# Score products of rounded parts, and softmax sums divided out in the output stage

## The chip, the core and the metric

The kernel runs on one core of one Trainium2 chip. The metric is device time of one execution, in microseconds (us). Engines: PE is TensorE, DVE is VectorE, ACT is ScalarE, POOL is GpSimd, SP is SyncE, which here only issues DMAs.

## The reference

A layer of attention with a paged key and value cache (32 sequences, 32 new tokens each, 512 cached positions, 32 query heads on 8 key heads, head size 128), then a small conditional mix. What matters, cut:

```python
q = rope(rmsnorm(x @ Wq.T)); k = rope(rmsnorm(x @ Wk.T)); v = x @ Wv.T
k_all = concatenate([k_cache[block_table], k]); v_all = concatenate([v_cache[block_table], v])
scores = where(valid, q @ k_all.T / sqrt(128), -1e30)      # 544 keys
o = softmax(scores) @ v_all
x = x + o @ Wo.T
x = x + einsum('bct,bcd->bdt', x, weights[condition])
```

## The kernel before

Three stages follow each other, each a block that all engines enter and leave together. `project` makes q, k and v (products of rounded parts: each fp32 operand is split into a high part rounded to fp32r and a low part, the difference, and hi x hi, hi x lo and lo x hi are added up). `attend` does the attention, `finish` the output projection and the mix.

`attend` runs over 256 units: 32 sequences (batches) of 8 key heads. A unit has 128 query rows (4 query heads of 32 tokens) and 544 keys. For each unit PE makes scores with plain fp32 products straight from the loaded tiles `q_raw` and `k_raw` (L705 to L710), into one of two PSUM buffers; DVE adds the mask and takes the row maximum (L861) and turns it into a bias (L873); ACT takes the exponential with its row sum (L769); DVE takes the reciprocal of the sum (L869); POOL multiplies the exponentials by it (L813, `pn`); PE transposes `pn` in four blocks (L719), ACT copies that to SBUF (L757), and PE multiplies it with the values (L738). Every second unit the 32 new keys of two units are transposed (L725), every fourth the new values of four units are multiplied in (L745), and ACT writes four units' outputs out (L785 to L788).

Each engine has a list of its own in program order, written as a software pipeline. In PE's round u stand the products of unit u, the transposes of u-3 and the value products of u-4; in DVE's the maximum of u-2 and the reciprocal of u-3; in ACT's the copy of u-3 and the exponential of u; in POOL's the gathers for unit u-6 and the normalization of u-4. Counting semaphores order the engines: `s_done` after the products, `max_done`, `bias_done`, `exp_done`, `rec_done`, `pn_done`, `pt_done` and `pt_evac` for the transposes and their copy, `pv_done` and `fpv_done` for the value products. PE waits with the products of u for the maximum of u-2, since there are two PSUM buffers.

SP loads, for each batch, the queries, the new keys (twice) and 16 pages of keys, as soon as the products of the batch two before are done (L687), then new values, and stores outputs (L670) in that order; it goes round once in 8 units. POOL gathers the cached values, four gathers a batch (L177). `key` buffers and value buffers hold two batches each.

`finish` takes 32 heads in turn. For each, DVE splits the weights and the outputs into high and low parts (L959 to L964), and PE makes 8 tiles of three products of 512 columns (L984 to L986). Two key heads' outputs stay in SBUF (`o_raw`), those of the other six are loaded back from DRAM, 2 MB with 1 MB of weights for four heads at a time (L918, L919). DVE may split a head when PE has ended the head two before. Head 0 is split at the end of `attend` (L842 to L882).

## Time and profile before

| | |
|---|---|
| median of 3 runs | 1171.1 us (1170.88 to 1171.35) |
| profiled execution | 1171.02 us, of which the span of the program's instructions is 1168.9 us |
| busy in the span | PE 97%, DVE 54%, ACT 56%, POOL 49% |
| stages in the span | project to 330 us, attend to 983 us, finish to the end |

Busy times are of the profiled execution; where a row gives all engines, their order is PE, PE weight loads, DVE, ACT, POOL. A group of instructions is named by its line, engine and operation, then what it writes and reads; "x4" on a timeline merges neighbours of a kind. Ends of matmuls are modelled, so the distance between two starts says what one costs. What stands in brackets at a row's end is the time the engine sat idle before it and what ended that.

### The profile page before, as it was taken

The page shows a single profiled execution, that of the slowest core. Times are in us where ns is not written, and L with a number is a line of the kernel's source. Part 1 is how long each engine was busy: PE and PEld are TensorE (multiplying, and loading weights), DVE is VectorE, ACT ScalarE, POOL GpSimd, SP SyncE. Part 2 cuts the span into 40 slices and gives each one's busy share as a digit, 9 for nine tenths or more (in the row PEclk, how much of TensorE's full clock was granted, in tenths as well). Part 3 has the DMA queues.
Part 4 walks back from the last instruction along what each step waited for, and adds up shares of the span by engine and source line. Part 5 has one row for each costly group of instructions (what it writes and reads, how often), then busy time and mean ns, then how long its engine had stood idle before and what let it go on. Part 6 is the DMA issues. An engine that isn't in the chain of part 4 may idle for free. (4 is left out here: it accounts for less than half of the span.)

```text
span 1168.9 us, 25261 instructions
## 1 busy us (share of the span) xinstructions
PE 1138.0 (97%) x6608; PEld 958.7 (82%) x6608; DVE 631.3 (54%) x1635; ACT 652.7 (56%) x1433; POOL 576.2 (49%) x663
## 2 busy tenths in 40 slices
PE   7988999999979999999999999999999999999998
PEld 5866788888858888888888888888888887888885
DVE  6299998888853343434444444344443444554555
ACT  4344555555557777777777777777777774000000
POOL 0178899889945555545555555545555551000000
PEclk9999999999989999999999999999999999999999
DMA  6555333442268888787879788887879763463421
GB/s 236 203 175 171 109 118 117 148 130 82 90 201 282 267 285 278 266 279 261 289 249 305 251 282 269 272 280 264 283 261 299 247 221 100 135 188 113 135 80 72
DMA packets 202167, 242.36 MB, mean 207 GB/s; under 512 B 18835, under 2 KB 166803, under 8 KB 200724
## 3 DMA queue, kind: packets, MB, share of 16 engines
q1 hardware_dynamic: 182162, 174.70, 46.9%
q0 software_dynamic: 18432, 67.12, 16.8%
q10 hardware_dynamic: 1538, 0.13, 0.1%
q8 instruction: 15, 0.25, 0.1%
q14 instruction: 20, 0.16, 0.0%
HBM read 202.04 MB, written 39.85 MB: 207 GB/s over the span
## 5 line engine op out<-in xcount | busy, mean ns | idle before, releaser
L861 DVE CUSTOM_DVE_ANT_0 prob<-scores,mask 128x544 f32<-128x544 f32 x256 | 185.5, 725 | 362.1 <-PE scores L708 356.6
L813 POOL TENSOR_SCALAR pn<-prob,rtotal 128x544 f32<-128x544 f32 x256 | 190.9, 746 | 232.1 <-DVE rtotal L869 201.1
L708 PE MATMUL scores<-k_raw,q_raw 128*128 128x288 f32 (+1 forms) x1024 | 279.9, 397 | 4.7 <-DVE top_s L861 2.6
L738 PE MATMUL outT<-pT,v_raw 128*128 128x128 f32 x2048 | 270.3, 275 | 0.0
L738 PEld LDWEIGHTS outT<-pT,v_raw 128*128 128x128 f32 x2048 | 248.8, 192 | 0.0
L769 ACT ACTIVATE prob<-prob,nbias,q_scale 128x544 f32<-128x544 f32 x256 | 215.3, 841 | 48.3 <-DVE nbias L873 44.4
L708 PEld LDWEIGHTS scores<-k_raw,q_raw 128*128 128x128 f32 x1024 | 181.8, 193 | 63.0 <-issue 32.1
L757 ACT COPY pT<-probsT 128x512 f32<-128x512 f32 x256 | 150.2, 587 | 113.8 <-PE probsT L719 103.4
L177 POOL DMA_INDIRECT v_raw<-in_v_c,row_now x128 | 140.3, 1096 | 38.4 <-issue 25.5
L477 POOL TENSOR_TENSOR o_raw<-o_raw,v_raw 128x256 f32<-128x256 f32 x160 | 142.3, 909 | 27.4 <-ACT o_raw L436 26.9
L719 PE MATMUL probsT<-ident,pn 128*128 128x128 f32 x1024 | 153.9, 273 | 0.0
L394 PE MATMUL QP<-w_hi,x_hi 128*128 128x512 f32 x368 | 150.9, 410 | 1.0 <-DVE w_lo L554 1.0
L719 PEld LDWEIGHTS probsT<-ident,pn 128*128 128x128 f32 x1024 | 127.9, 141 | 26.4 <-issue 0.9
L396 PE MATMUL QP<-w_hi,x_lo 128*128 128x512 f32 x368 | 144.5, 393 | 0.0
L395 PE MATMUL QP<-w_lo,x_hi 128*128 128x512 f32 x368 | 143.5, 390 | 0.0
L433 ACT ACTIVATE o_raw<-QP 128x512 f32<-128x512 f32 x80 | 47.9, 599 | 121.2 <-PE QP L396 121.2
L396 PEld LDWEIGHTS QP<-w_hi,x_lo 128*128 128x128 f32 x368 | 69.0, 188 | 15.6
L394 PEld LDWEIGHTS QP<-w_hi,x_hi 128*128 128x128 f32 x368 | 69.2, 188 | 13.7 <-issue 0.8
L395 PEld LDWEIGHTS QP<-w_lo,x_hi 128*128 128x128 f32 x368 | 69.5, 189 | 12.2
L485 POOL TENSOR_TENSOR q_rs<-ms,minus_half 128x4 f32 (+1 forms) x64 | 74.5, 1164 | 5.7 <-DVE ms L564 5.3
L765 ACT COPY pT_fresh<-freshT 32x128 f32<-32x128 f32 x256 | 65.0, 254 | 3.1
L745 PE MATMUL outT<-pT_fresh,v_fresh 128*128 128x512 f32 x128 | 65.5, 594 | 0.0
(98 smaller groups left out, 1412.6 us busy)
## 6 DMA issues: line engine op xcount, KB each, us to landing
k_raw<-in_kT SPq DMA_DIRECT2D x512, 128.0 KB
kq_fresh<-o_raw SPq DMA_DIRECT2D x80, 256.0 KB, 2.3
q_raw<-kq_fresh SPq DMA_DIRECT2D x32, 512.0 KB, 4.5
...
o_raw<-heads_out SPq DMA_DIRECT2D x6, 2048.0 KB, 9.5
wo_raw<-in_w_all SPq DMA_DIRECT2D x11, 1024.0 KB, 5.5
...
wo_raw<-in_woT SPq DMA_DIRECT2D x8, 1024.0 KB, 11.6
```

What stands on the lines that cost most here:

```text
L177: nc.gpsimd.indirect_dma_start(sh.v_raw[:, par, c, :], None, v_c, bass.IndirectOffsetOnAxis(sh.row_now[:, par, c:c + 1], 0), bounds_check= ...
L394: nc.tensor.matmul(bank[:, :], x_hi[:, k, cols], w_hi[:, slot, k, :], start=(k == 0), stop=False)
L395: nc.tensor.matmul(bank[:, :], x_hi[:, k, cols], w_lo[:, slot, k, :], start=False, stop=False)
L396: mm = nc.tensor.matmul(bank[:, :], x_lo[:, k, cols], w_hi[:, slot, k, :], start=False, stop=(k == KC - 1))
L477: tt = nc.gpsimd.tensor_tensor(o[:, :, a:a + 64], r[:, :, c:c + 64], rope_s[:, qk, tile:tile + 1, a:a + 64].to_broadcast([P, 4, 64]), ALU. ...
L708: mm = nc.tensor.matmul(out[:, at * PSIZE:(at + many) * PSIZE], q_raw[:, par, h * P:(h + 1) * P], k_raw[:, par, first + at:first + at + ma ...
L719: tr = nc.tensor.transpose(TPa[:, c * P:(c + 1) * P], pn[:, v.slot(NS), at + c * P:at + (c + 1) * P], ident[:, :])
L738: mm = nc.tensor.matmul(out, v_raw[:, par, c, hd], pT[:, w.slot(2), c * P:(c + 1) * P], start=(c == 0 and w.slot(GROUP) == 0), stop=False, ...
L757: nc.scalar.copy(pT[:, v.slot(2), :], TPa[:, :]).then_inc(pt_evac, 1)
L769: nc.scalar.activation(prob[:, u.slot(NS), :], prob[:, u.slot(NS), :], ACT.Exp, bias=nbias[:, u.slot(NS):u.slot(NS) + 1], scale=q_scale[:, ...
L813: nc.gpsimd.tensor_scalar(pn[:, v.slot(NS), :], prob[:, v.slot(NS), :], rtotal[:, v.slot(NS):v.slot(NS) + 1], 1.0, ALU.mult, ALU.mult).the ...
L861: nc.vector.tensor_tensor_reduce(prob[:, p4, :], scores(v.slot(2)), mask[:, places(h).start * S:places(h).start * S + KEYS], 1.0, -3e38, A ...
```

## The change

Products. The scores are made from rounded parts, as the other two stages make theirs: POOL rounds a unit's 544 keys (`k_hi`) and, once for four units, four units' queries (`q_hi`); DVE subtracts them from the fp32 values (`k_lo`, `q_lo`); PE makes two halves of 272 columns, three products each, in place of two fp32 products of 288 and 256 columns. `k_hi` and `k_lo` have two buffers, so POOL waits for the products of u-2. SP may load new keys when the parts of the old ones are made.

Softmax. POOL's normalization, its tile `pn` and DVE's reciprocal in every unit go. PE transposes the exponentials themselves (`prob`, now 8 buffers deep). The row sums of all units stay in `total`; at the end of `attend` PE transposes them by key head (`turn_sums`, once for the first key head before the last units, for the other seven behind the last), DVE takes the reciprocals, SP writes them to DRAM (`r_f`) and reads them back broadcast over all partitions into the spent key buffers, 2 MB for four heads. In `finish` DVE multiplies each head's outputs by them before it splits them; for head 0 this stands at the end of `attend`.

Order. ACT's copy and output work move up by one round (u-2 and u-3), POOL's gathers to lag 5 at heads 1, 2, 3 and 4.

With `EVERY = 1` each unit is rounded. The diff, cut:

```diff
 GROUP = 4
+EVERY = 1
 TOK = B * S
 TILES = TOK // P
...
 LO_AT = (2, 4, 5, 6)
-GATHER_LAG = 6
-GATHER_AT = (1, 3, 5, 6)
+GATHER_LAG = 5
+GATHER_AT = (1, 2, 3, 4)
...
         self.w_lo = self.sb("wo_lo_even", [P, HID], F32R)
+        self.r_rows = self.sb("r_rows", [S, HK * P])
+        self.rows_sent = self.sem("r_rows_sent")
+        self.r_first, self.r_in = self.sem("r_first"), [self.sem("r_in0"), self.sem("r_in1")]
...
+def spread(sums, hk, first, many):
+    return sums[hk, first:first + many].rearrange("r b s -> (r b s)").partition_broadcast(P).rearrange("p (r t) -> p r t", r=many)
+def sums_buffer(sh, par):
+    return sh.k_raw[:, par, :, :].rearrange("p a c -> p (a c)")[:, 0:R * TOK].rearrange("p (r t) -> p r t", r=R)
...
-        NS = 4
+        NS = 8
...
+        q_hi = sb("q_hi", [P, 2, GROUP // EVERY, P], F32R)
+        q_lo = sb("q_lo", [P, 2, GROUP // EVERY, P], F32R)
...
         prob = sb("prob", [P, NS, KEYS])
-        pn = sb("pn", [P, NS, KEYS])
         top_s = sb("top_s", [P, NS])
         nbias = sb("nbias", [P, NS])
-        total = sb("total", [P, NS])
-        rtotal = sb("rtotal", [P, NS])
+        total = sb("total", [P, UNITS])
         pT = sb("pT", [P, 2, CACHED])
...
+        def part_slot(u):
+            return (u.j // EVERY) % 2
+        def head_keys(par, h):
+            return k_raw[:, par, places(h), h * PSIZE:(h + 1) * PSIZE]
+        def split_out(buf, u):
+            return buf[:, part_slot(u), :].rearrange("p (n c) -> p n c", c=PSIZE)
+        def group_queries(par, h):
+            return q_raw[:, par, h * P:(h + GROUP) * P].rearrange("p (e c) -> p e c", c=P)[:, EVERY - 1:GROUP:EVERY, :]
...
-                    wait(sp, s_done, before(1))
+                    wait(sp, qlo_done, before(GROUP))
+                    wait(sp, klo_done, before(EVERY))
...
                     load_fresh(nc, sh, kq_f, par, b)
                     load_pages(par, page)
                     wait(sp, fpv_done, before(GROUP))
                     load_fresh_v(nc, sh, v_f, par, b)
                     store(par, trip * 2 + (par - 2), before(GROUP))
-            for par in range(2):
-                store(par, B - 2 + par, (UNITS + (par - 1) * HK) // GROUP)
+            rows = late.r_rows[:, :].rearrange("b (k r s) -> b k r s", r=R, s=S)
+            sp.wait_ge(rec_done, 1)
+            sp.dma_start(r_f[0].rearrange("r b s -> b r s"), rows[:, 0]).then_inc(late.rows_sent, 16)
+            store(0, B - 2, (UNITS - HK) // GROUP)
+            sp.wait_ge(late.rows_sent, 16)
+            sp.wait_ge(klo_done, UNITS // EVERY - HK // EVERY)
+            sp.wait_ge(s_done, UNITS - HK)
+            r_even = sums_buffer(sh, 0)
+            sp.dma_start(r_even[:, 0:1, :], spread(r_f, 0, 0, 1)).then_inc(late.r_first, 16)
+            sp.dma_start(r_even[:, 1:, :], spread(r_f, 0, 1, R - 1)).then_inc(late.r_in[0], 16)
+            sp.wait_ge(rec_done, 3)
+            sp.dma_start(r_f[1:].rearrange("k r b s -> b k r s"), rows[:, 1:]).then_inc(late.rows_sent, 16)
+            store(1, B - 1, UNITS // GROUP)
         @block.tensor
         def _(pe):
+            def turn_sums(out, heads):
+                for i, hk in enumerate(heads):
+                    tr = nc.tensor.transpose(out[:, i * P:(i + 1) * P], total[:, hk:UNITS:HK], ident[:, :])
+                return tr
             def step(u):
                 if u.within(UNITS):
                     par, h = (u.j // HK) % 2, u.j % HK
-                    if h == 0:
+                    if rounded(u):
+                        wait(pe, klo_done, splits(u, 1))
...
-                        wait(pe, q_in[par], trips(u) * 16)
+                    if u.slot(GROUP) == 0:
+                        wait(pe, qlo_done, groups(u, 1))
                     wait(pe, max_done, u.n(-1))
-                    first, cols = places(h).start, slice(h * PSIZE, (h + 1) * PSIZE)
-                    out = scores(u.slot(2))
-                    for at, many in ((0, FIRST), (FIRST, NPG - FIRST)):
-                        mm = nc.tensor.matmul(out[:, at * PSIZE:(at + many) * PSIZE], q_raw[:, par, h * P:(h + 1) * P],
-                                              k_raw[:, par, first + at:first + at + many, cols], start=True, stop=True)
+                    if rounded(u):
+                        qh, ql = (t[:, groups_slot(u), u.slot(GROUP) // EVERY, :] for t in (q_hi, q_lo))
+                        for half in range(2):
+                            ks = slice(half * HALF, (half + 1) * HALF)
+                            kh, kl = k_hi[:, part_slot(u), ks], k_lo[:, part_slot(u), ks]
+                            out = SP_[u.slot(2)][:, half, 0:HALF]
+                            nc.tensor.matmul(out, qh, kh, start=True, stop=False)
+                            nc.tensor.matmul(out, qh, kl, start=False, stop=False)
+                            mm = nc.tensor.matmul(out, ql, kh, start=False, stop=True)
...
                     mm.then_inc(s_done, 1)
                 v = u.back(3)
                 if v.within(UNITS):
-                    wait(pe, pn_done, v.n(1))
+                    wait(pe, exp_done, v.n(1))
                     if v.slot(2) == 1:
                         wait(pe, fresh_evac, pairs(v))
                     wait(pe, pt_evac, v.n())
+                    if v.static() and v.n() == UNITS - HK + 1:
+                        pe.wait_ge(rec_done, 1)
                     at = v.slot(2) * S
                     for c in range(4):
-                        tr = nc.tensor.transpose(TPa[:, c * P:(c + 1) * P], pn[:, v.slot(NS), at + c * P:at + (c + 1) * P], ident[:, :])
+                        tr = nc.tensor.transpose(TPa[:, c * P:(c + 1) * P], prob[:, v.slot(NS), at + c * P:at + (c + 1) * P], ident[:, :])
                     tr.then_inc(pt_done, 1)
...
+                    if v.static() and v.n() == UNITS - HK:
+                        wait(pe, fresh_evac, pairs(v))
+                        turn_sums(TPf[0:S, P:2 * P], range(1)).then_inc(rt_done, 1)
+                    if v.static() and v.n() == UNITS - 1:
+                        turn_sums(SP_[0][0:S, 0, :], range(1, 5)).then_inc(rt_done, 1)
+                        turn_sums(SP_[0][0:S, 1, 0:3 * P], range(5, HK)).then_inc(rt_done, 1)
...
-            run(pe, step, 4)
+            run(pe, step, 4, straight_end=True)
...
-                v = u.back(3)
+                v = u.back(2)
                 if v.within(UNITS):
                     wait(act, pt_done, v.n(1))
...
                     nc.scalar.activation(prob[:, u.slot(NS), :], prob[:, u.slot(NS), :], ACT.Exp,
                                          bias=nbias[:, u.slot(NS):u.slot(NS) + 1], scale=q_scale[:, bass.ds(u.n(), 1)],
-                                         accum_out=total[:, u.slot(NS):u.slot(NS) + 1]).then_inc(exp_done, 1)
...
-            run(act, step, 4)
+            run(act, step, 3)
...
+            def round_queries(g):
+                par, h = (g.j // HK) % 2, g.j % HK
+                landed = [(q_in[par], trips(g) * 16)] if h == 0 else []
+                waits(pool, pool_passed, landed + [(s_done, g.n(-GROUP))])
+                nc.gpsimd.tensor_scalar(q_hi[:, groups_slot(g), :, :], group_queries(par, h), 1.0, 1.0, ALU.mult, ALU.mult).then_inc(qhi_done, 1)
             def step(u):
+                if u.static() and u.n() == 0:
+                    round_queries(u)
+                if u.within(UNITS) and rounded(u):
+                    par, h = (u.j // HK) % 2, u.j % HK
+                    landed = [(k_in[par], trips(u) * (16 * PLACES))] if h == EVERY - 1 else []
+                    waits(pool, pool_passed, landed + [(s_done, u.n(-2 * EVERY + 1))])
+                    nc.gpsimd.tensor_scalar(split_out(k_hi, u), head_keys(par, h), 1.0, 1.0, ALU.mult, ALU.mult).then_inc(khi_done, 1)
+                g = u.back(-2)
+                if g.slot(GROUP) == 0 and g.within(UNITS):
+                    round_queries(g)
                 x = u.back(GATHER_LAG)
                 if x.within(UNITS - HK) and x.j % HK in (0,) + GATHER_AT:
...
-                v = u.back(4)
-                if v.within(UNITS):
-                    spent = [(ft_done, pairs(v, -1))] if v.slot(2) == 0 else []
-                    waits(pool, pool_passed, [(rec_done, v.n(1)), (pt_done, v.n(-3))] + spent)
-                    nc.gpsimd.tensor_scalar(pn[:, v.slot(NS), :], prob[:, v.slot(NS), :], rtotal[:, v.slot(NS):v.slot(NS) + 1], 1.0,
-                                            ALU.mult, ALU.mult).then_inc(pn_done, 1)
-            run(pool, step, 4, straight_end=True)
+            run(pool, step, GATHER_LAG, straight_end=True)
...
+            def split_queries(g):
+                par, h, gs = (g.j // HK) % 2, g.j % HK, groups_slot(g)
+                wait(dve, qhi_done, groups(g, 1))
+                nc.vector.tensor_tensor(q_lo[:, gs, :, :], group_queries(par, h), q_hi[:, gs, :, :].bitcast(F32), ALU.subtract).then_inc(qlo_done, 1)
...
                     move_scales()
-                if u.static() and u.n() == UNITS + 2:
+                if u.static() and u.n() == UNITS:
                     split_first_weight()
+                if u.static() and u.n() == UNITS - 2:
+                    dve.wait_ge(rt_done, 1)
+                    nc.vector.reciprocal(late.r_rows[:, 0:P], TPf[0:S, P:2 * P]).then_inc(rec_done, 1)
                 v = u.back(2)
...
                                                 ALU.is_ge, ALU.mult).then_inc(mask_done, 1)
                     masked = [(mask_done, batch(v) + 1)] if h == 0 else []
-                    waits(dve, dve_passed, masked + [(s_done, v.n(1)), (pn_done, v.n(-3))])
-                    nc.vector.tensor_tensor_reduce(prob[:, p4, :], scores(v.slot(2)),
-                                                   mask[:, places(h).start * S:places(h).start * S + KEYS], 1.0, -3e38, ALU.add, ALU.max,
+                    spent = [(ft_done, pairs(v, -3))] if v.slot(2) == 0 else []
+                    waits(dve, dve_passed, masked + [(s_done, v.n(1)), (pt_done, v.n(-7))] + spent)
+                    nc.vector.tensor_tensor_reduce(halves(prob[:, p4, :]), scores(v),
+                                                   halves(mask[:, places(h).start * S:places(h).start * S + KEYS]), 1.0, -3e38, ALU.add, ALU.max,
                                                    accum_out=top_s[:, p4:p4 + 1]).then_inc(max_done, 1)
-                w = u.back(3)
-                if w.within(UNITS):
-                    p4 = w.slot(NS)
-                    wait(dve, exp_done, w.n(1))
-                    wait(dve, pn_done, w.n(-3))
-                    nc.vector.reciprocal(rtotal[:, p4:p4 + 1], total[:, p4:p4 + 1]).then_inc(rec_done, 1)
                 if v.within(UNITS):
                     p4 = v.slot(NS)
                     wait(dve, max_done, v.n(1))
                     nc.vector.tensor_tensor(nbias[:, p4:p4 + 1], top_s[:, p4:p4 + 1], sh.q_nscale[:, bass.ds(v.n(), 1)], ALU.mult).then_inc(bias_done, 1)
-            run(dve, step, 3)
+                if u.within(UNITS) and u.slot(GROUP) == 0:
+                    split_queries(u)
+                if u.within(UNITS) and rounded(u):
+                    par, h = (u.j // HK) % 2, u.j % HK
+                    wait(dve, khi_done, splits(u, 1))
+                    nc.vector.tensor_tensor(split_out(k_lo, u), head_keys(par, h), split_out(k_hi, u).bitcast(F32), ALU.subtract).then_inc(klo_done, 1)
+            run(dve, step, 2, straight_end=True)
+            dve.wait_ge(rt_done, 3)
+            nc.vector.reciprocal(late.r_rows[:, P:5 * P], SP_[0][0:S, 0, :]).then_inc(rec_done, 1)
+            nc.vector.reciprocal(late.r_rows[:, 5 * P:], SP_[0][0:S, 1, 0:3 * P]).then_inc(rec_done, 1)
             dve.wait_ge(o_evac, UNITS // GROUP - 1)
+            dve.wait_ge(late.r_first, 16)
             o_src = sh.o_raw[:, 0, :, 0:S]
-            o_hi, o_lo = (t.rearrange("p (b s) -> p b s", s=S) for t in (late.o_hi, late.o_lo))
+            o_hi, o_lo, r_now = (t.rearrange("p (b s) -> p b s", s=S) for t in (late.o_hi, late.o_lo, sums_buffer(sh, 0)[:, 0, :]))
+            nc.vector.tensor_tensor(o_src, o_src, r_now, ALU.mult).then_inc(first_split, 1)
+            dve.wait_ge(first_split, 3)
             nc.vector.tensor_copy(o_hi, o_src).then_inc(first_split, 1)
-            dve.wait_ge(first_split, 3)
+            dve.wait_ge(first_split, 4)
             nc.vector.tensor_tensor(o_lo, o_src, o_hi.bitcast(F32), ALU.subtract)
...
                 sp.dma_start(w_raw[:, par, :, :], woT[bass.ds(g, 1)].rearrange("o r p n -> p (o r) n")).then_inc(w_in[par], 16)
+                src = r_f[bass.ds(g, 1)].rearrange("o r b s -> (o r b s)").partition_broadcast(P).rearrange("p (r t) -> p r t", r=R)
+                sp.dma_start(r_buf[par][:, :, :], src).then_inc(r_in[par], 16)
+            sp.wait_ge(late.rows_sent, 32)
...
+            sp.dma_start(r_buf[1][:, :, :], spread(r_f, 1, 0, R)).then_inc(r_in[1], 16)
             sp.dma_start(x_sb[:, :, :], x_tok.rearrange("(t p) n -> p t n", p=P)).then_inc(x_in, 16)
...
+                if u.static() and u.n() == 1:
+                    wait(dve, r_in[0], 16)
                 wait(dve, tile_done, u.n(-1) * TILES)
                 src = o_raw[:, par, :, r * S:(r + 1) * S]
-                hi, lo = (t[p2].rearrange("p (b s) -> p b s", s=S) for t in (o_hi, o_lo))
+                hi, lo, now = (t.rearrange("p (b s) -> p b s", s=S) for t in (o_hi[p2], o_lo[p2], r_buf[par][:, r, :]))
+                nc.vector.tensor_tensor(src, src, now, ALU.mult).then_inc(norm_done, 1)
                 nc.vector.tensor_copy(w_hi[p2][:, :], w_raw[:, par, r, :]).then_inc(whi_done, 1)
+                wait(dve, norm_done, u.n())
                 nc.vector.tensor_copy(hi, src).then_inc(ohi_done, 1)
                 wait(dve, whi_done, u.n())
                 nc.vector.tensor_tensor(w_lo[p2][:, :], w_raw[:, par, r, :], w_hi[p2][:, :].bitcast(F32), ALU.subtract)
...
```

## Rows read from the trace of the kernel before

**Rows 1.** Stages: stretch, length, busy us (count) per engine, clock, DMA share, GB/s.

```profile
330.00:345.00 15.00, 11.99 (x50) 9.32 (x51) 10.21 (x41) 7.69 (x16) 5.15 (x7) 0.76 0.60 192
345.00:978.00 633.00, 633.00 (x4279) 551.40 (x4278) 259.54 (x1040) 475.18 (x1102) 328.46 (x405) 1.00 0.80 265
```

**Rows 2.** Timeline of PE, four units: start, length, engine, line, operation.

```profile
639.90 1.08 PE L708 MATMUL scores<-k_raw,q_raw 128*128 128x288 f32 x4
640.82 0.60 PE L719 MATMUL probsT<-ident,pn 128*128 128x128 f32 x4
...
649.97 1.08 PE L708 MATMUL scores<-k_raw,q_raw 128*128 128x288 f32 x4
```

**Rows 3.** Waits, 400 to 900 us: total us, times, longest.

```profile
DVE prob L861 <- PE scores L708: 280.9, 196, 2.1
```

**Rows 4.** Timeline of PE in the output stage: first and last of sixteen.

```profile
1099.61 0.39 PE L984 MATMUL Y<-wo_hi_odd,o_hi_odd 128*128 128x512 f32 x1
...
1103.01 0.39 PE L984 MATMUL Y<-wo_hi_even,o_hi_even 128*128 128x512 f32 x1
```

**Rows 5.** Page, costliest groups: count | busy us, mean ns | idle before, releaser.

```profile
L861 DVE CUSTOM_DVE_ANT_0 prob<-scores,mask 128x544 f32<-128x544 f32 x256 | 185.5, 725 | 362.1 <-PE scores L708 356.6
L813 POOL TENSOR_SCALAR pn<-prob,rtotal 128x544 f32<-128x544 f32 x256 | 190.9, 746 | 232.1 <-DVE rtotal L869 201.1
L177 POOL DMA_INDIRECT v_raw<-in_v_c,row_now x128 | 140.3, 1096 | 38.4 <-issue 25.5
L477 POOL TENSOR_TENSOR o_raw<-o_raw,v_raw 128x256 f32<-128x256 f32 x160 | 142.3, 909 | 27.4 <-ACT o_raw L436 26.9
```

**Rows 6.** Groups by form, 985 to 1150 us, columns as in rows 5.

```profile
L964 DVE TENSOR_TENSOR o_lo_odd<-o_raw,o_hi_odd 128x1024 fp32r<-128x1024 f32 x16 | 19.5, 1219 | 0.0
L962 DVE TENSOR_TENSOR wo_lo_odd<-wo_raw,wo_hi_odd 128x512 fp32r<-128x512 f32 x16 | 11.0, 686 | 0.0
L960 DVE CAST o_hi_odd<-o_raw 128x1024 fp32r<-128x1024 f32 x16 | 11.0, 685 | 0.0
L959 DVE CAST wo_hi_odd<-wo_raw 128x512 fp32r<-128x512 f32 x15 | 6.4, 427 | 40.0 <-PE Y L986 40.0
```

**Rows 7.** Groups by form, 400 to 900 us, columns as in rows 5.

```profile
L873 DVE TENSOR_TENSOR nbias<-top_s,q_nscale 128x1 f32<-128x1 f32 x199 | 31.8, 160 | 12.3
L856 DVE TENSOR_SCALAR mask<-key,seq_f 128x512 f32<-128x512 f32 x25 | 12.2, 487 | 0.0
```

**Rows 8.** Timeline of SP's queue, one batch.

```profile
572.24 8.73 SPq L666 DMA_DIRECT2D k_raw<-in_kT  x16
...
590.79 0.34 SPq L188 DMA_DIRECT2D q_raw<-kq_fresh  x1
```

**Rows 9.** DMA issues, whole run: count, KB each, median us to landing.

```profile
q_raw<-kq_fresh SPq DMA_DIRECT2D x32, 512.0 KB, 4.5
o_raw<-heads_out SPq DMA_DIRECT2D x6, 2048.0 KB, 9.5
wo_raw<-in_woT SPq DMA_DIRECT2D x8, 1024.0 KB, 11.6
```

**Rows 10.** Timeline, start of the attention stage.

```profile
330.39 3.69 PE L708 MATMUL scores<-k_raw,q_raw 128*128 128x288 f32 x8 [2.06 <-PEq L213]
...
331.32 3.52 DVE L833 TENSOR_SCALAR q_scale<-q_rs 32x64 f32<-32x64 f32 x16
...
340.76 1.08 PE L708 MATMUL scores<-k_raw,q_raw 128*128 128x288 f32 x4
```

**Rows 11.** Timeline, end of the attention stage.

```profile
981.82 0.59 ACT L788 COPY o_out<-outT 128x512 f32<-128x512 f32 x1 [1.63 <-PE outT L745]
...
983.21 0.47 PE L984 MATMUL Y<-wo_hi_even,o_hi_even 128*128 128x512 f32 x1 [1.43 <-PEq L588]
```

**Rows 12.** Timeline, two instructions side by side near 975 us.

```profile
974.66 0.81 POOL L813 TENSOR_SCALAR pn<-prob,rtotal 128x544 f32<-128x544 f32 x1 [1.64 <-DVE rtotal L869]
...
974.92 1.09 DVE L844 TENSOR_TENSOR wo_lo_even<-wo_raw,wo_hi_even 128x512 fp32r<-128x512 f32 x1
```

46 lines of the change are left out of this document (35 added, 11 removed).

## The prediction

> **What bounds the kernel now.** I read the busy shares by stage first [rows 1]. The attention stage (345 to 978 us) is more than half of the time, and in it PE is busy for all of its 633 us, DVE for 41%, ACT for 75%, POOL for 52%; the DMA engines are busy for 0.80. A busy PE may still be waiting inside, so I read its timeline next [rows 2]: products of a unit start at 639.90, the transposes behind them at 640.82, and after four units the same place is reached at 649.97. That is 10.07 us for four units, 2.518 each, and 0.92 of each unit is products. Last I read who waits [rows 3]: DVE's largest wait in 500 us is for PE's products, and no wait of PE for another engine stands in that view. So TensorE's own instruction stream sets this stage, and what shortens it is worth its full length until another engine's work per unit exceeds the new one. The sum below is made against the profiled execution, 1171.0 us (span 1168.9 and 2.1 around it); the median of the runs, 1171.1, is the same to 0.01%.
>
> **Products.** Today a unit's two fp32 products run as four instructions of 288 or 256 columns in 0.92 us, so 0.230 for 272 columns: two clocks a column at 2.4 GHz (0.2267) and 0.003. The change runs six products of rounded parts, 272 columns each. Rounded products stand in the output stage with 512 columns: fifteen of them from 1099.61 to 1103.01 [rows 4], 0.2267 each, one clock a column (0.2133) and 0.0133. For 272 columns that gives 0.1133 + 0.0133 = 0.127 if the extra belongs to the instruction, 0.1205 if it grows with the columns, 0.117 if it shrinks to the 0.003 of the fp32 row. I take 0.127: an extra that belongs to the instruction is the plainest reading of a row with one size, and it is the dearer. Six take 0.760, so a unit falls by 0.160 to 2.358; over the 252 units behind the start (counted below) **-40.3 us**. The ends give -49.6 and -55.4.
>
> By the Trainium skill (TensorE: Matmul & The Clock Gate, Back-to-back issue gap) a warm product takes N/2.4 + 2.5 ns, an estimate of 116 ns for 272 columns, and the sum would be near 1121. The row above differs: 0.2267 for 512 columns against the 0.216 of that formula, so I keep to the row.
>
> **Splitting keys and queries.** POOL loses the normalization, 0.746 [rows 5], and gains a rounding of the same 544 elements. Its source is strided and its output rounded, which no row of POOL shows: below it is that normalization when undisturbed, 0.72 at most, and no gain is in it, since the count of elements is the same; above, two-input POOL work at 0.909 for 256 elements, so 1.93 for 544 [rows 5]. I take 0.72, since it is the same operation with one input. Once in four units 512 query elements are rounded, 0.68. With two gathers in four units (1.096 and some 0.2 of issue) POOL has 4 x 0.72 + 0.68 + 2.6 = 6.2 of 9.43 us: free until a rounding takes 1.54. DVE loses a reciprocal (0.16) and gains k_lo, by the two-input row 0.686 x 544/512 = 0.73 [rows 6], and q_lo, 0.69 in four units. Per unit: maximum and accumulator 0.81, bias 0.16, k_lo 0.73, q_lo 0.17, mask 0.49/8 = 0.06 [rows 5, 7], gaps 0.1, together 2.03 of 2.358. Both are hidden behind PE, at nothing. If that cover went, POOL's work would cost what it has over 9.43 and DVE's what it has over 2.358.
>
> **The added waits.** PE now waits for k_lo before each product; behind that wait stand the transposes and outputs of older units, so all of PE. The chain: products of u-2 end, DVE takes its maximum and bias (0.4 to the start, 0.97), POOL rounds unit u meanwhile (0.72), DVE makes k_lo (0.73, with q_lo 1.42). That is 2.1 to 2.8 us. PE has 2 x 2.36 - 0.76 = 3.95 between the two, so 1.1 are spare even with the queries, and nothing is paid. DVE waits for POOL's rounding with the next maximum behind it, and ACT's exponential behind that; since the transposes of a unit come three PE rounds after its products, that too has over 2 us. POOL waits for the products of u-2 with the gathers behind it; a batch's last gather moves from the 12th to the 9th round of POOL's order, so values come earlier than before. ACT keeps its work, 75% of 633 now and 80% of the shorter stage; its copies move one unit earlier in its order, in front of an exponential that is not needed for two rounds.
>
> **Loads.** SP issues pages from 572.24 to 580.97, and the next batch at 590.79 [rows 8]. A queries' load lands 4.5 us after its issue [rows 9], so I put the last page's landing, an estimate, at 586, 15 us after the first issue. The change frees the keys when their parts are made, some 2.7 us before the products end, and needs them some 4 us before the next use. The window of 8 units is 18.9 + 1.6 - 1.3 = 19.2 us: enough by 4. The DMA share rises to 0.80 x 2.518/2.358 = 0.85, still below 1.
>
> **Start.** Before, products of two units run at once (330.39) and DVE's 3.5 us of moving scales lie behind them; the fifth unit's products start at 340.76 [rows 10]. Now POOL must round queries and keys (1.4 behind its first memset) and DVE split both (1.4) before the first product, near 334.5; then come the scales (3.8), k_lo of unit 1, and mask, maximum, bias and split of unit 0 (2.4), and two more units at DVE's 1.7 and 2.4 us. The fifth product starts near 345.3: **+4.5 us** (3 to 7; the clock granted in 330 to 345 was 0.76 [rows 1], and it may stay low for longer).
>
> **End.** PE turns the sums, seven transposes after the last unit, 0.8. DVE then has two reciprocals of 512 and 384 elements, which no row shows at this size: 0.6 each at the rate of the maximum (0.725 for 544 [rows 5]); a gain is excluded, since the work is new; above I allow five times that, 3 each. The multiplication of 1024 elements (1.22 as the two-input row of that size [rows 6]), the copy (0.69) and the difference (1.22) follow. Before, the last PV ended and ACT copied (981.82), and the output stage began at 983.21 [rows 11] with head 0 split long ago. Now DVE ends some 2 us later than ACT: with the turning **+2.9 us** (2 to 8). The first row of sums goes through DRAM 20 us earlier, so its two transfers, at under 5 us each as [rows 9], are hidden; SP's stores behind those waits have nothing behind them but the end. PE's one wait for the first reciprocal, before the transposes of unit 249, holds it for some tenths at most, DVE being two rounds ahead.
>
> **Output stage.** DVE gains 1.22 for each head. It waits 2.67 of a head's 5.44 us (24 products) for PE [rows 6] and works 2.77: 4.0 fits, nothing. The loads gain 2 MB of sums to 3 MB. Two of these are there 9.5 us after issue, the third at 11.6 [rows 9]; 5 MB take some 19, and the window is four heads, 21.8. Nothing, and without that cover 2 us for each of six loads more.
>
> **Sum.** 1171.0 - 40.3 + 4.5 + 2.9 = **1138.1 us**.
>
> **Rivals.** (a) The rounded product costs 0.117 to 0.1205: 1171.0 - 49.6 + 7.4 = 1129 to 1123. For: the extra of the fp32 row. Against: the 512-column row. 0.15.
>
> (b) DVE and POOL get in each other's way, mildly. A two-input DVE instruction of 512 elements took 1.09 beside POOL's normalization, and that one 0.81 [rows 12]; alone they take 0.69 and 0.72. Blocked, k_lo costs up to 0.4 more in most units, and DVE at 2.39 to 2.45 becomes the bound: 9 to 24 us given back, 1147 to 1162. Against: POOL's rounding starts with DVE's maximum, which has one input in SBUF, and is over before k_lo. 0.13.
>
> (c) The same, but every bias, k_lo and q_lo waits for a whole POOL instruction (0.72, and 0.17 for the queries): DVE has 2.03 + 0.89 = 2.92 a unit, and 256 x (2.92 - 2.518) + 7 makes 1281. It binds from 0.33 of blocking a unit, and is slower than before from 0.46; a rounding of over 1.67 on POOL would do the same by itself. For: the rows of (b) show that one of two waits for the other, and the change puts both engines on two-input work and roundings for every unit. Against: their work together is 0.72 + 0.73 + 0.16 + 0.34 = 1.95 of 2.358, so even one after the other it fits. 0.10, at 1175 to 1280.
>
> By the Trainium skill (SBUF — State Buffer, Who interferes with whom) a DVE instruction with two SBUF inputs and a GpSimd instruction that reads SBUF exclude each other, and the later waits for the whole of the first. The row of 1.09 agrees; by that rule alone, with an order as unlucky as in (c), the time is (c)'s.
>
> (d) The gain is eaten: landings late by 1 us in each of the 32 batches, or the sums' loads slower than other loads by 5 us in each of six: within 0.2% of before. 0.02.
>
> **How the numbers follow.** Forecast 0.60 (own range 1130 to 1147, from the bounds of start and end and a product between 0.121 and 0.127), (a) 0.15, (b) 0.13, (c) 0.10, (d) 0.02. Faster by over 0.2% (about what a measurement of this kernel can tell from no change) are the forecast, (a) and (b): 0.88; slower is (c), 0.10. The range reaches to (a)'s bound with the short start, 1120, and through (b) to 1165; outside lie (c), (d) and little else.
>
> **What would show it.** Products of a unit to its transposes in 0.76 us; four units in 9.43; PE still without a wait; k_lo at 0.73 and the POOL rounding at 0.72; fifth product near 345; output stage at 32 heads of 5.44. Wrong would be: PE waiting for DVE's k_lo each unit, k_lo or the bias at a mean much above these, or a rounded product far from 0.127.

## The result, and the profile after

| | before | after |
|---|---|---|
| median of the runs, us | 1171.2 | 1156.2 |
| ratio, 95% interval | | 0.987, 0.9855 to 0.9889 |
| profiled run; its span | 1171.0; 1168.9 | 1156.3; 1154.0 |

The change gives 15 us where the prediction had 33. It is faster, and inside the range, but more than half of the forecast gain is missing. Six marks on PE's timeline divide the difference. The units are counted by the first of their four transposes; "last fresh" is the start of the second of the two products with the new values that close the attention (a row of the profile merges the two and gives the first's start).

| stretch on PE | before | after | change | predicted |
|---|---|---|---|---|
| to the transposes of unit 0 | 340.2 | 344.7 | +4.5 | +4.5 |
| to those of unit 251 | 630.7 | 602.2 | -28.5 | -40.3 |
| to the last fresh product | 10.3 | 11.5 | +1.2 | +0.8 (the turning) |
| to the first product of the output stage | 2.0 | 7.1 | +5.1 | +2.1 |
| its head 0 | 5.6 | 8.3 | +2.8 | 0 |
| the other 31 heads and the end | 180.2 | 180.2 | 0.0 | 0 |

So two things are to be explained: 11.8 us too little gained in the units, and 6.2 too much lost at the end (0.4, 3.0 and 2.8). First the busy shares by stage in the trace of after (columns as in [rows 1]):

```profile
345.00:955.00 610.00, 602.71 (x4820) 568.33 (x4819) 483.66 (x1108) 470.29 (x1112) 425.39 (x468) 1.00 0.84 279
955.00:965.00 10.00, 4.00 (x30) 3.16 (x29) 8.54 (x5) 1.68 (x4) 0.00 (x0) 0.81 0.17 43
965.00:972.00 7.00, 6.47 (x16) 5.15 (x17) 4.12 (x6) 0.00 (x0) 0.95 (x1) 0.54 0.82 312
```

PE, which was busy in all of 633 us, now idles for 7 us in 610 (ends of products are modelled, so a busy PE can hide part of a wait); DVE is at 79% in place of 41%. In the next row PE is busy 4 us in 10, and in the last it runs at a granted clock of 0.54. The waits of after between 400 and 900 us (total, times, longest) name what the first 7 us wait for, where [rows 3] had no wait of PE:

```profile
PEld scores L778 <- DVE k_lo L978: 7.8, 13, 0.7
PE scores L778 <- DVE k_lo L978: 5.6, 14, 0.5
```

From unit to unit, the transposes of after stand in a steady pattern of 9.41 us for four units, with products 0.125 apart:

```profile
639.12 0.60 PE L798 MATMUL probsT<-ident,prob 128*128 128x128 f32 x4
...
640.93 0.29 PE L778 MATMUL scores<-k_hi,q_hi 128*128 128x272 f32 x1
641.05 0.29 PE L779 MATMUL scores<-k_lo,q_hi 128*128 128x272 f32 x1
...
648.53 0.60 PE L798 MATMUL probsT<-ident,prob 128*128 128x128 f32 x4
```

But once in every 16 units, always behind the seventh of them, one step is 0.68 longer. It happens 14 times in regular order (the first is 0.56), and a few times in the last 28 units, together 11.7 us. The first step of the stage is some 0.5 shorter than the pattern, so the units stand 11.3 over it. One such place, on the timelines of POOL, DVE and PE:

```profile
624.76 1.55 POOL L181 DMA_INDIRECT v_raw<-in_v_c,row_now  x1 [0.17 <-issue]
626.34 0.68 POOL L895 TENSOR_SCALAR k_hi<-k_raw 128x544 fp32r<-128x544 f32 x1
626.96 0.64 POOL L886 TENSOR_SCALAR q_hi<-q_raw 128x512 fp32r<-128x512 f32 x1
627.55 0.65 POOL L895 TENSOR_SCALAR k_hi<-k_raw 128x544 fp32r<-128x544 f32 x1
...
627.05 1.73 DVE L978 TENSOR_TENSOR k_lo<-k_raw,k_hi 128x544 fp32r<-128x544 f32 x1
...
627.38 1.06 PE L823 MATMUL outT<-pT,v_raw 128*128 128x128 f32 x8
628.84 0.39 PE L778 MATMUL scores<-k_hi,q_hi 128*128 128x272 f32 x1 [0.40 <-DVE k_lo L978]
```

POOL has just made four gathers in four rounds and is late. Its three roundings stand back to back. k_lo starts beside the second and takes 1.73, which is its own 0.72 and 1.0 more: it ends at 628.78, 0.58 behind the end of the third rounding. PE's products wait for it. The costliest groups show what this does to the means (after; compare [rows 5, 7]):

```profile
L895 POOL TENSOR_SCALAR k_hi<-k_raw 128x544 fp32r<-128x544 f32 x256 | 186.4, 728 | 146.4 <-PE scores L780 142.2
L978 DVE TENSOR_TENSOR k_lo<-k_raw,k_hi 128x544 fp32r<-128x544 f32 x256 | 202.0, 789 | 24.9 <-POOL k_hi L895 23.9
L181 POOL DMA_INDIRECT v_raw<-in_v_c,row_now x128 | 191.8, 1499 | 36.7 <-issue 23.7
L972 DVE TENSOR_TENSOR nbias<-top_s,q_nscale 128x1 f32<-128x1 f32 x256 | 67.7, 264 | 31.9 <-DVE top_s L966 1.1
```

The bias has gone from 0.160 to 0.264, the gather from 1.096 to 1.499. The end of the attention, DVE's timeline and PE's first product of the output stage:

```profile
956.40 3.35 DVE L983 RECIPROCAL r_rows<-scores 32x512 f32<-32x512 f32 x1 [5.61 <-PE scores L759]
959.67 2.48 DVE L984 RECIPROCAL r_rows<-scores 32x384 f32<-32x384 f32 x1
962.08 1.15 DVE L989 TENSOR_TENSOR o_raw<-o_raw,k_raw 128x1024 f32<-128x1024 f32 x1
...
964.00 1.23 DVE L993 TENSOR_TENSOR o_lo_even<-o_raw,o_hi_even 128x1024 fp32r<-128x1024 f32 x1
...
965.53 0.76 PE L1106 MATMUL Y<-wo_hi_even,o_hi_even 128*128 128x512 f32 x1 [6.53 <-PEq L602]
```

Two reciprocals take 5.8 where the sum had 1.2, and PE stands idle for 6.53.

### The profile page after: what moved, and what is told of

Its sections match the earlier page's. It is cut to its first block and busy times, and to the rows that moved or that the text cites. A ratio compares the mean times of both kernels' runs of the same rounds, so it can differ in the third digit from the quotient of the medians.

```text
span 1154.0 us, 26597 instructions
## 1 busy us (share of the span) xinstructions
PE 1106.5 (96%) x7128; PEld 976.0 (85%) x7128; DVE 900.0 (78%) x1734; ACT 642.9 (56%) x1433; POOL 673.4 (58%) x727
## 5 line engine op out<-in xcount | busy, mean ns | idle before, releaser
L895 POOL TENSOR_SCALAR k_hi<-k_raw 128x544 fp32r<-128x544 f32 x256 | 186.4, 728 | 146.4 <-PE scores L780 142.2
L978 DVE TENSOR_TENSOR k_lo<-k_raw,k_hi 128x544 fp32r<-128x544 f32 x256 | 202.0, 789 | 24.9 <-POOL k_hi L895 23.9
L778 PE MATMUL scores<-k_hi,q_hi 128*128 128x272 f32 x512 | 190.3, 372 | 16.6 <-DVE k_lo L978 16.5
L798 PE MATMUL probsT<-ident,prob 128*128 128x128 f32 x1024 | 153.8, 273 | 0.4 <-ACT pT L842 0.4
L780 PE MATMUL scores<-k_hi,q_lo 128*128 128x272 f32 x512 | 148.8, 291 | 0.0
L779 PE MATMUL scores<-k_lo,q_hi 128*128 128x272 f32 x512 | 148.5, 290 | 0.0
L778 PEld LDWEIGHTS scores<-k_hi,q_hi 128*128 128x128 f32 x512 | 98.3, 192 | 36.7 <-DVE k_lo L978 21.1
L798 PEld LDWEIGHTS probsT<-ident,prob 128*128 128x128 f32 x1024 | 121.9, 140 | 1.3 <-issue 1.1
L779 PEld LDWEIGHTS scores<-k_lo,q_hi 128*128 128x128 f32 x512 | 98.6, 193 | 14.6 <-issue 14.6
L780 PEld LDWEIGHTS scores<-k_hi,q_lo 128*128 128x128 f32 x512 | 97.6, 191 | 0.0
```

Of the source, the lines that this page charges most:

```text
L778: nc.tensor.matmul(out, qh, kh, start=True, stop=False)
L779: nc.tensor.matmul(out, qh, kl, start=False, stop=False)
L780: mm = nc.tensor.matmul(out, ql, kh, start=False, stop=True)
L798: tr = nc.tensor.transpose(TPa[:, c * P:(c + 1) * P], prob[:, v.slot(NS), at + c * P:at + (c + 1) * P], ident[:, :])
L895: nc.gpsimd.tensor_scalar(split_out(k_hi, u), head_keys(par, h), 1.0, 1.0, ALU.mult, ALU.mult).then_inc(khi_done, 1)
L978: nc.vector.tensor_tensor(split_out(k_lo, u), head_keys(par, h), split_out(k_hi, u).bitcast(F32), ALU.subtract).then_inc(klo_done, 1)
```

## Experiments: what the stall of 0.68 is

Two theories. A: a two-input VectorE instruction waits while GpSimd works on instructions that read SBUF, and if two stand back to back, for both. B: GpSimd is merely late, and whatever depends on it comes late. The first run takes one of GpSimd's three roundings away.

```
-    pool: nc.gpsimd.tensor_scalar(q_hi[:, groups_slot(g), :, :], group_queries(par, h), 1.0, 1.0, ...)   # round u, g = u + 2
+    act:  nc.scalar.copy(q_hi[:, groups_slot(g), :, :], group_queries(par, h))                          # round u, g = u + 4
```

> ScalarE rounds the queries (one copy of 512 columns per four units, behind the exponential four units ahead) and GpSimd no longer does; all else is the changed kernel. The changed kernel took 1156.2. Theory A (a two-input VectorE instruction that meets two GpSimd instructions back to back waits for both, k_lo of unit 10 of each 16 took 1.73 in place of 0.72, and PE stalls 0.68 each time): one of the pair is gone, so k_lo stays under 1.3, the stall after every 16th unit goes, and the 11 us that the stalls took come back: 1145 to 1147. Rival B (GpSimd is only late, after four gathers in a row of 1.50 each): the round with the gather and the rounding loses 0.62, lateness falls as well, and the time is also 1145 to 1148; this run alone doesn't tell A from B, the next two do. Rival C (the stall has another source, ScalarE or the loads): 1156 or more, as ScalarE gets 0.6 per four units more.

Measured: 1143.6, ratio to before 0.976 (0.9748 to 0.978). The regular stalls are gone, and with them 10.1 of the 11.3 us that the units stood over their pattern; most of the rest of the gain is 0.9 at the start and 1.0 in head 0. As expected, it doesn't tell A from B. The next run gives GpSimd back the time, but not the read:

```
+    pool: nc.gpsimd.memset(fill_q[:, :], 0.0)      # 640 columns, where the queries were rounded
```

> As the run with ScalarE rounding the queries, but GpSimd writes zeros into an unused tile of 640 columns at the place where it rounded the queries (a fill of 1024 columns took 0.95, so some 0.6, as long as the rounding had). It keeps GpSimd as busy and as late as in the changed kernel, but reads nothing. Theory A (VectorE is held while GpSimd reads SBUF): no stall, within 2 us of the run before it, 1145 to 1148, with k_lo at most 1.3. Rival B (GpSimd late): the stalls of 0.68 in every 16 units are there again, 1155 to 1157. A variant of A in which any GpSimd instruction holds VectorE, writing too, would also give 1155 to 1157, but then with k_lo at 1.7 in the stall, where B has k_lo at its 0.72 and k_hi late.

Measured: 1144.0 (0.9746 to 0.9778), no regular stall. The same unit as above, in this run (POOL, then DVE):

```profile
621.73 0.66 POOL L901 TENSOR_SCALAR k_hi<-k_raw 128x544 fp32r<-128x544 f32 x1
622.32 0.64 POOL L904 MEMSET fill_q<- 128x640 f32 x1
622.92 0.73 POOL L901 TENSOR_SCALAR k_hi<-k_raw 128x544 fp32r<-128x544 f32 x1
...
622.42 0.73 DVE L984 TENSOR_TENSOR k_lo<-k_raw,k_hi 128x544 fp32r<-128x544 f32 x1
```

GpSimd is as late as before (its gathers took 1.50 here too) and its three instructions stand as close. But k_lo starts beside the fill and takes 0.73. B alone is out. The last of this set puts a read back, of an unused tile, on which nothing depends:

```
+    pool: nc.gpsimd.tensor_scalar(fill_q[:, 0, :], fill_q[:, 1, :], 1.0, 1.0, ALU.mult, ALU.mult)   # 512 columns
```

> The kernel in which ScalarE rounds the queries, with an idle copy on GpSimd in their place: 512 columns read from one unused tile and written to another, where the run with a fill wrote 640 columns and read nothing. No instruction depends on it. The fill took 1144.0 and had no stall in the 16-unit rhythm. Theory A (a two-input VectorE instruction waits for GpSimd instructions that read SBUF): the stalls of 0.68 come back, k_lo shows instructions of 1.7 and a mean of 0.78, 1154 to 1156. Rival D (the stall came from the chain over q_hi, that is the rounded queries arriving late at VectorE or PE, not from the port): no stall, 1144.

Measured: 1155.4 (0.9844 to 0.9877); the stalls are back, the first of 0.60 and 13 of 0.67 to 0.69:

```profile
626.38 0.62 POOL L906 TENSOR_SCALAR fill_q<-fill_q 128x512 f32<-128x512 f32 x1
626.96 0.64 POOL L903 TENSOR_SCALAR k_hi<-k_raw 128x544 fp32r<-128x544 f32 x1
...
626.45 1.74 DVE L986 TENSOR_TENSOR k_lo<-k_raw,k_hi 128x544 fp32r<-128x544 f32 x1
```

Between this row of 1.74 and the 0.73 above, GpSimd's instruction takes as long (0.62 and 0.64) and stands in the same place; one reads 512 columns and writes them, the other reads nothing and writes 640. A is shown, and the chain over q_hi (rival D) is out. The Trainium skill (SBUF — State Buffer, Who interferes with whom) has this rule: a VectorE instruction with two SBUF inputs contends with a GpSimd instruction that reads SBUF, not with one that only writes. The pair of runs agrees with it, 1.74 against 0.73. Of VectorE's two-port modes the Trainium skill (same section) says that whoever issues first holds the shared ports for the whole instruction and the other blocks. Here VectorE waited for two GpSimd instructions, the second of which began 0.5 after k_lo.

That leaves the question why one unit in 16. GpSimd's lateness was tested by spreading the gathers, with all reads in place:

```
-GATHER_AT = (1, 2, 3, 4)
+GATHER_AT = (1, 3, 4, 6)
```

> The changed kernel with the four gathers of a batch in rounds 1, 3, 4 and 6 of its eight in place of 1, 2, 3 and 4: the same work on GpSimd, but never more than two gathers in a row. Rival B (lateness from four gathers in a row): GpSimd catches up between them, the stall goes, 1145 to 1148. Theory A (instructions back to back): the pair of k_hi and q_hi stands back to back as before, but a third one (k_hi of the next unit) follows at once only where GpSimd is late; the stall of 0.68 should become 0.3 or less, 1146 to 1151. If the stall stays at 0.68, 1156, both are wrong about lateness. If the last gather lands too late, PE waits on values once per eight units and the time goes above 1156.

Measured: 1164.1 (ratio 0.992, 0.9901 to 0.9944), slower than the changed kernel. The stalls behind the seventh unit are gone, but the last gather lands late, in nearly every batch, for 20 us in all, 0.2 to 1.5 a time. Of the value products between 400 and 900 us:

```profile
L823 PE MATMUL outT<-pT,v_raw 128*128 128x128 f32 x1653 | 220.9, 277 | 8.9 <-DMA v_raw<-in_v_c,row_now 8.3
```

So the last one was taken a round back, in pairs with a pause:

```
-GATHER_AT = (1, 2, 3, 4)
+GATHER_AT = (1, 2, 4, 5)
```

> The changed kernel with the four gathers in rounds 1, 2, 4 and 5 of the eight in place of 1, 2, 3 and 4. With 1, 3, 4 and 6 the stall of 0.68 was gone but the last gather landed late (0.3 to 1.5 per eight units, 20 in all). Theory (the stall needs GpSimd late, by gathers in a row, and its two roundings back to back under a k_lo): two gathers and a pause keep it on time, the last lands one round, 2.36, earlier than with 6, in time: 1144.5 to 1147. Rival (the last gather is late still): 1147 to 1156. Rival (two in a row with the rounding of queries are enough for the stall): 1155 to 1157.

Measured: 1145.3 (0.9763 to 0.9795), no regular stall, and one constant is worth 10.9, nearly what taking the queries off GpSimd is worth (12.6). k_lo over the whole run, here and in after (min, median, max in ns):

```profile
L978 DVE TENSOR_TENSOR k_lo<-k_raw,k_hi x256: 708/724/1185, 333.2 to 936.4; 128x544 fp32r<-128x544 f32 x128
```

```profile
L978 DVE TENSOR_TENSOR k_lo<-k_raw,k_hi x256: 708/725/1735, 333.0 to 946.1; 128x544 fp32r<-128x544 f32 x128
```

k_lo is still blocked at times (its mean between 400 and 900 us is 0.779 here, 0.783 in after), but for at most one instruction, and that hides behind PE. The stall needs both: reads, and so much lateness that a third read follows at once.

Why it comes in one batch of two, and not in each, can be read in the trace of after, though no run tried it. These are the batch with the stall above and the one behind it, POOL and DVE together:

```profile
620.97 0.69 DVE L945 TENSOR_TENSOR q_lo<-q_raw,q_hi 128x512 fp32r<-128x512 f32 x1
620.99 1.18 POOL L895 TENSOR_SCALAR k_hi<-k_raw 128x544 fp32r<-128x544 f32 x1
...
640.49 0.67 POOL L895 TENSOR_SCALAR k_hi<-k_raw 128x544 fp32r<-128x544 f32 x1
640.54 0.63 DVE L972 TENSOR_TENSOR nbias<-top_s,q_nscale 128x1 f32<-128x1 f32 x1 [0.15 <-DVE top_s L966]
641.10 0.68 DVE L945 TENSOR_TENSOR q_lo<-q_raw,q_hi 128x512 fp32r<-128x512 f32 x1
...
645.82 0.62 POOL L886 TENSOR_SCALAR q_hi<-q_raw 128x512 fp32r<-128x512 f32 x1
646.81 0.79 POOL L895 TENSOR_SCALAR k_hi<-k_raw 128x544 fp32r<-128x544 f32 x1 [0.36 <-PE scores L780]
```

The waiting goes both ways. In the first batch q_lo is there 0.02 before a rounding between the gathers, and the rounding takes 1.18: GpSimd loses 0.5. In the second the rounding comes first and takes its 0.67. When the three roundings come there, the third has to wait 0.36 for PE, so no two reads meet k_lo. The 1.17 to 1.18 comes back every 16 units.

The last run of this set halves the rounding by the kernel's own setting:

```
-EVERY = 1
+EVERY = 2
```

> The changed kernel with its own setting for rounding every second unit alone; the other half take the unrounded two products as the kernel before did. So one part of the change is half undone. By the trace a rounded unit's products take 0.76 and four units 9.41, an unrounded one's 0.92 and four units 10.07: four units 9.74, 63 times 0.33 is 20.7 more. GpSimd and VectorE have half the rounding to do, so the stalls go (11.3): 1165 to 1167, and the fifth product up to 1 earlier. Rival (the stall has nothing to do with GpSimd's load): 1176 to 1178. Rival (a rounded and an unrounded unit by turns cost PE something, its mode changing): more than 9.8 per four units.

Measured: 1160.8 (ratio 0.991, 0.9897 to 0.993). Four units take 9.746, against 9.74 worked out, and there are no stalls: the price of the products is right on both sides. The time is 4 us under the expectation, of which 2.6 are an earlier unit 0 and 0.6 a faster head 0. The other 1.5 lie in the units, and 1.2 of them in the first step: it is 1.7 shorter than the pattern, as in the kernel before (1.6), where after's is 0.5 shorter.

## Experiments: the end and the start

First the reciprocals; this kernel leaves the inversion out.

```
-    nc.vector.reciprocal(late.r_rows[...], ...)
+    nc.vector.tensor_copy(late.r_rows[...], ...)       # in all three places
```

> The changed kernel with plain copies in place of the three reciprocals of the turned sums; the inversion is left out, so outputs are multiplied by the sums. Theory (the reciprocals of 512 and 384 columns took 3.35 and 2.48 where I took 0.6 each; in the gap PE stands 6.5 and its granted clock falls, so head 0 of the output stage takes 8.33 for 5.44): the two copies take 0.6 and 0.5, the gap between the last fresh product and the output stage falls from 7.55 to about 2.9, and head 0 runs at full clock, 5.4 to 5.8: 1148.5 to 1150. Rival (the clock falls for another reason, the gap without products before it): the gap goes but head 0 stays near 8.3: 1151 to 1152. Rival (the copies of turned sums from PSUM cost as much as reciprocals): 1156.

Measured: 1150.1 (0.9796 to 0.9828), at the upper end of the expected 1148.5 to 1150. The gap falls from 7.1 to 2.55, as expected. Head 0 doesn't come back: 7.2 after 8.3. PE's timeline and the stages around it:

```profile
960.44 0.66 PE L1106 MATMUL Y<-wo_hi_even,o_hi_even 128*128 128x512 f32 x1 [1.96 <-PEq L602]
960.90 0.63 PE L1107 MATMUL Y<-wo_lo_even,o_hi_even 128*128 128x512 f32 x1
...
964.41 0.39 PE L1107 MATMUL Y<-wo_lo_even,o_hi_even 128*128 128x512 f32 x1
```

```profile
958.00:960.00 2.00, 0.48 (x2) 0.00 (x0) 1.93 (x3) 0.58 (x1) 0.00 (x0) 1.00 0.37 62
960.00:964.00 4.00, 3.56 (x9) 2.81 (x10) 3.69 (x6) 0.00 (x0) 0.95 (x1) 0.57 0.97 348
964.00:966.00 2.00, 2.00 (x10) 1.63 (x9) 0.35 (x1) 0.00 (x0) 0.00 (x0) 1.00 0.94 393
```

Nine products run at the lower of TensorE's two levels, 1.2 GHz (0.43 apart, where [rows 4] have 0.227), after an idle of 1.96. In the kernel before the idle was 1.43 [rows 11] and the clock stayed. The reciprocals' part of the theory stands. The other part, head 0 at 5.4 to 5.8, failed: a shorter gap alone didn't bring the clock back, and the 1.1 that head 0 gained is within what it differs by (6.9 to 8.4) in the kernels whose gap is 7.1.

The same with the inversion kept, but made where the sums lie, on 128 partitions, before PE turns them:

```
+    if u.j == 4 and not (u.static() and u.n() == 4):
+        wait(dve, exp_done, u.n(-4))
+        invert(u.n(-4 - TRIP), TRIP)            # reciprocal of total[:, 16 columns], in place
...
-    nc.vector.reciprocal(late.r_rows[:, P:5 * P], SP_[0][0:S, 0, :])
+    nc.vector.tensor_copy(late.r_rows[:, P:5 * P], SP_[0][0:S, 0, :])
```

> The changed kernel, but the sums are inverted where they lie, 16 columns on 128 partitions at a time, once per 16 units and before PE turns them; after the turn they are only copied. The reciprocals of 32x512 and 32x384 took 3.35 and 2.48, some 6.5 ns per element of a partition; by that 16 columns cost 0.1 to 0.2, and all 256 together 1.7 in place of 6.8. Theory (the price goes by the elements of one partition, not by all): the gap falls from 7.1 to 2.5 as with plain copies, the stalls of 0.68 stay, VectorE's extra 0.15 per 16 units costs nothing: 1149 to 1151. Rival (a reciprocal has a large fixed price, 0.9 as its 32x128 form): 17 of them cost VectorE 0.9 each, some PE stalls more, and the time is 1151 to 1160.

Measured: 1149.7 (0.9793 to 0.9826), the gap 2.55 and the stalls unchanged. All 17 reciprocals together:

```profile
L951 DVE RECIPROCAL total<-total (+3 forms) x17 | 4.1, 240 | 3.7 <-ACT prob L856 3.7
```

16 columns take 0.243 and 7 take 0.201: some 5 ns a column and 0.17 fixed, against 6.5 ns a column in the 32x512 form. A column costs no more on 128 partitions than on 32. (The wide forms read PSUM, the narrow ones SBUF; that was not tried apart.) The other way to shorten the chain is its order:

```
-    reciprocals of heads 1 to 7; then multiply, cast, subtract of head 0
+    multiply, cast, subtract of head 0; then reciprocals of heads 1 to 7
```

> The changed kernel with one edit at the end of the attention: VectorE makes head 0 of the output stage (multiply 1.15, cast 0.69, subtract 1.23) before the reciprocals of the other seven heads' sums, and not behind them. VectorE stood 5.6 there before the reciprocals, and the sums of head 0 were on their way long before. Theory (the gap is a chain of VectorE instructions that stand one behind the other, the reciprocals at its middle): the chain shortens by the 3.1 of the three instructions, the gap of 7.1 between the last fresh product and the output stage becomes 4.0, and some of the clock of head 0 comes back: 1151.5 to 1153. Rival (head 0's sums land late, so that the three instructions wait and the reciprocals behind them too): no gain, 1156 to 1157. The clock: a copy in place of the reciprocals left PE idle 1.96 there, and head 0 still took 7.2 where the kernel before had 5.6 after an idle of 1.43; so I expect head 0 at 7 to 8 here, not at 5.5.

Measured: 1153.8 (0.9833 to 0.9866), above the expected 1151.5 to 1153. The three instructions do leave the chain, but the gap falls by 2.0 only, not 3.1:

```profile
953.48 1.23 DVE L990 TENSOR_TENSOR o_lo_even<-o_raw,o_hi_even 128x1024 fp32r<-128x1024 f32 x1
955.60 3.35 DVE L992 RECIPROCAL r_rows<-scores 32x512 f32<-32x512 f32 x1 [0.90 <-PE scores L759]
958.88 2.48 DVE L993 RECIPROCAL r_rows<-scores 32x384 f32<-32x384 f32 x1
962.77 1.23 DVE L1079 TENSOR_TENSOR o_raw<-o_raw,k_raw 128x1024 f32<-128x1024 f32 x1 [1.41 <-PEq L602]
```

DVE is done at 961.36, yet the next stage starts 1.4 later, where after had 0.3: what is late now is, by the order of the code, SP's two issues behind the last reciprocal (the sums' store and the last heads' store). They end at 962.31 in the trace, and the first product stands at 962.76. That is argued from the code and these times, not tried by itself.

At the start, the scales:

```
-    dve: nc.vector.tensor_scalar(qs[...], qr[...], SCALE, None, ALU.mult)        # 16 times
+    act: nc.scalar.activation(qs[...], qr[...], ACT.Copy, scale=SCALE)
```

> The changed kernel, but the 17 small instructions that lay out the scales at the start of the attention run on ScalarE, which stands idle there, and not on VectorE between the first k_lo and the first maximum (4.24). Theory (VectorE's queue sets the start: the second unit's products wait 3.5 for it): the fifth product comes 3.5 to 4.2 earlier than 345.8: 1152 to 1153. Rival (the scales are needed by the first exponential in any case and ScalarE takes as long): ScalarE starts them at 330 and not at 334, so at least 2 come back even at twice the duration: 1154. Rival (something else is late at the start, GpSimd's first roundings of 1.7): less than 1 comes back, 1155.5 to 1156.5.

Measured: 1151.5 (0.9809 to 0.9842), a little under the expected 1152 to 1153. Counted from SP's first issue of the stage, unit 0's transposes come at 10.8 in place of 14.4: 3.6 earlier, as the theory has it, although ScalarE needs 5.2 for the sixteen. The median fell by 4.7; the other 1.1 stay unplaced, since the profiled run (1153.4) was the longest of the four.

All of this in one kernel (the queries and the scales on ScalarE, the inversion early, head 0 first):

> All mends that the runs point to in one kernel: ScalarE rounds the queries (no stalls: 11.3), the sums are inverted before the turn, 16 columns at a time, and head 0's three instructions stand before the copies (the gap of 7.1 falls to that of the kernel before, 2.0), the scales are laid out on ScalarE (3 to 4.5 at the start). If the gains add up: 1156.2 less 11.3, less 5.1, less 1.5 to 2.8 for head 0's clock, less 3 to 4.5: 1132 to 1136. Rival (they hide one another: VectorE's and GpSimd's relief at the end lets the same last store or the last heads' transfer set the gap, and ScalarE with queries and scales becomes late): 1138 to 1143. Whether the clock of head 0 holds: the kernel before kept it after an idle of 1.43, and after 1.96 it fell; the idle expected here is 1.4 to 1.6, so 5.6 for head 0 if the idle sets it.

Measured: 1137.0, ratio 0.971 (0.9692 to 0.9725). The gap is 2.03 and head 0 takes 5.57: after an idle of 1.44 the clock holds, as after 1.43 in the kernel before. That the length of the idle alone decides this is not shown.

```profile
949.02 0.47 PE L1123 MATMUL Y<-wo_hi_even,o_hi_even 128*128 128x512 f32 x1 [1.44 <-PEq L602]
```

It misses its 1132 to 1136 at the start: on ScalarE the first queries stood behind the scales.

```profile
330.10 5.16 ACT L845 ACTIVATE q_scale<-q_rs 32x64 f32<-32x64 f32 x16 [1.72 <-PEq L227]
...
335.74 0.62 ACT L857 CAST q_hi<-q_raw 128x512 fp32r<-128x512 f32 x1
...
337.87 0.60 PE L778 MATMUL scores<-k_hi,q_hi 128*128 128x272 f32 x1 [10.11 <-DVE k_lo L987]
```

```
-    round_queries(u) after move_scales()
+    round_queries(u) before move_scales()
```

> The kernel with all mends (1137.0), with the first queries rounded on ScalarE ahead of the 17 small instructions of the scales and not behind them. There the rounding began at 335.7 and the first product at 337.9, where the changed kernel has 331.4 and 334.3. Theory (ScalarE's order at the start is all that is left there): the first product falls to 334.0 to 334.6, the scales end 0.6 later, at 336.3, when the first maximum is just there, so the first exponential waits at most 0.6 for them, and the time is 1133 to 1135. Rival (the first exponential, with its table load of 1.28, sets the start in any case, behind the scales): 1136 to 1137.5.

Measured: 1132.9, ratio 0.967 (0.9658 to 0.969), the fastest of all. The first product stands at 333.6, and unit 0's transposes at 339.7, where the kernel before had 340.2: the start is paid back whole. 1.4 us of stalls remain, in units 228 to 248, behind one gather that waits 2.9 us for its issue; that was not followed further.

## Why the prediction was right, and where it was wrong

**Products: right.** 0.127 per product and 9.43 for four units were said; 0.125 and 9.41 came (9.40 to 9.41 in every run that rounds each unit). From a unit's first product to its transposes the trace has 0.84 (640.47 to 641.31), not the 0.76 that was to show it: the first product starts 0.08 early, under the product before it. The formula that the prediction set aside, 0.116 for 272 columns, is short of the 0.125. The dearer of the three readings of [rows 4], an extra that belongs to the instruction, was the true one; rival (a) is out.

**The added waits: wrong, and 11.3 of the 18 us that are missing.** The step was "1.1 are spare even with the queries, and nothing is paid". The chain was costed with k_lo at 0.73 in every unit. In one unit of 16, behind four gathers, it takes 1.73; with the time by which POOL is late, that is 0.68 more than the 1.1 that were spare. The row for it lay in the trace of before [rows 12]: a two-input instruction of 0.69 took 1.09 beside one POOL instruction. I used it in rival (b) for an even 0.4 in most units, and set against it that "POOL's rounding ... is over before k_lo". That is so in most units (median of k_lo 0.725). What failed is that a mean load (POOL 6.2 of 9.43) was read as a cover for every unit, though the gathers are all in one half of a batch. The gather, costed at 1.096, also took 1.50. So rival (b) had the mechanism and, by luck more than by its working, the amount (1147 to 1162); it placed it in the wrong units.

**Loads and the move of the gathers: half right.** No load was late in after. But the earlier gathers, counted as a gain ("values come earlier than before"), are what makes POOL late: with a pause between them (1145.3) the 11 us come back.

**Start: right.** +4.5 said, +4.5 by unit 0's transposes; the fifth product stood at 345.83 (+5.1), 345.3 said. That DVE's scales set it was right too.

**End: a term that was mis-sized, and one that was missing.** The reciprocals were taken at 0.6 each from a maximum of 544 elements; they take 3.35 and 2.48, 4.6 more, near the bound of 3 each that stood in the same sentence. The clock of head 0, 2.8 at the level of 1.2 GHz, was nowhere in the sum: I asked what the idle costs PE, and not what PE is like behind it. Together 7.9 where 2.1 stood behind the turning, and 9.1 with the turning: outside the range of 2 to 8 for this part, which the 6.3 without the clock would have met.

**Output stage: right.** 31 heads take what they took, to 0.03 us; DVE's 1.22 more and the sums' loads are hidden.

**Sum.** +4.5 - 39.8 + 11.3 + 1.2 + 5.1 + 2.8 = -14.9, which is the difference of the spans. The -39.8 is what the units gained (28.5) and the 11.3. The patterns give the same by themselves: 0.165 a unit over 251 units is 41.4, less some 1.5 by which the first step in the kernel before was shorter than its own pattern. With the mends the difference becomes 38: 1132.9.
